# Context-cluster block: norms by transposed squares, value parts as bf16 views, bands scaled by ScalarE

**Profile.** The page is one execution under the profiler, slowest core; times in us unless marked ns, Lnnn a source line. Parts: engine busy times, 40 slices in busy tenths (PEclk is TensorE's granted clock), DMA queues, the critical chain, the costliest instruction groups (busy, mean ns, idle before and its releaser), DMA issues.

```text
span 4747.4 us, 141619 instructions
## 1 busy us (share of the span) xinstructions
PE 4436.3 (93%) x51792; PEld 4259.2 (90%) x51792; DVE 3599.6 (76%) x7894; ACT 3326.7 (70%) x8843; POOL 3219.1 (68%) x3519
## 2 busy tenths in 40 slices
PE   2888999999999999999999999999999999999992
PEld 2788999999999999999999999999999999999982
DVE  5766778887887878887788878887788777777763
ACT  5766677777777777777777767777777776666652
POOL 2555666676777777777777767777777777777762
PEclk8999999999999999999999999999999999999996
DMA  5544455586877778777777767777678776666668
GB/s 182 126 100 110 113 121 129 136 189 165 186 189 186 181 169 189 184 189 178 174 189 181 190 164 182 190 186 187 162 187 191 186 167 145 155 150 156 155 153 261
DMA packets 1823073, 798.83 MB, mean 168 GB/s; under 512 B 1629216, under 2 KB 1629616, under 8 KB 1822384
## 3 DMA queue, kind: packets, MB, share of 16 engines
q1 hardware_dynamic: 1822384, 789.77, 68.7%
HBM read 395.15 MB, written 260.05 MB: 138 GB/s over the span
## 4 chain that ended last, share of the span: by engine, by line
PE 70%; POOL 13%; issue 6%; POOLq 4%; ACT 3%; DMA 2%; SPq 1%; DVE 1%; ACTq 0%; DVEq 0%
PE bank L1136 48%; PE bank L1302 8%; PE bank L1244 6%; PE bank L1289 4%; POOL xl L722 3%; PE bank L1275 3%; POOL vals L729 2%; POOL dl L736 2%; POOL vpart L676 2%; POOL fin L682 2%; DMA out<-fin 1%; DMA chunk<-x 1%; ACT xh L874 1%; ACT ysq L865 1%; POOLq L579 0%
## 5 line engine op out<-in xcount | busy, mean ns | idle before, releaser
L722 POOL TENSOR_TENSOR xl<-xr,xh 128x512 fp32r<-128x512 f32 x512 | 654.7, 1279 | 584.4 <-ACT xh L874 569.9
L729 POOL TENSOR_TENSOR vals<-vals,vpart 128x528 f32<-128x528 f32 x512 | 614.8, 1201 | 519.2 <-ACT vpart L915 519.1
L1036 DVE TENSOR_TENSOR gath<-bank,mv 128x512 f32<-128x512 f32 x503 | 347.9, 692 | 622.9 <-PE bank L1244 622.0
L1021 DVE TENSOR_REDUCE rank<-bank 128x8 f32<-128x512 f32 x1024 | 694.8, 690 | 94.4 <-PE bank L1136 81.5
L849 ACT ACTIVATE yh<-bank,bpf 128x256 fp32r<-128x256 f32 x1024 | 428.4, 469 | 364.6 <-PE bank L1136 363.7
L1136 PE MATMUL bank<-xh,wph 128*128 128x256 f32 x2048 | 583.8, 285 | 92.7 <-POOL xl L722 58.8
L1046 DVE TENSOR_TENSOR hot<-bank,rank 128x512 bf16<-128x512 f32 x1024 | 655.6, 682 | 0.0
L676 POOL TENSOR_TENSOR vpart<-vals,vpart 128x528 bf16<-128x528 f32 x512 | 611.6, 1194 | 64.6 <-ACT vpart L843 64.5
L736 POOL TENSOR_TENSOR dl<-dsq,dh 128x512 fp32r<-128x512 f32 x503 | 649.6, 1291 | 6.6 <-ACT dsq L917 6.4
L889 ACT ACTIVATE dh<-bank 128x512 fp32r<-128x512 f32 x503 | 299.8, 596 | 481.8 <-PE bank L1275 481.5
L1136 PE MATMUL bank<-ch,yh 128*128 128x256 f32 x2048 | 620.9, 303 | 0.0
(11 more groups left out here) (204 smaller groups left out, 13241.6 us busy)
## 6 DMA issues: line engine op xcount, KB each, us to landing
xr<-x SPq DMA_DIRECT2D x1024, 128.0 KB, 2.5
mixed<-xr SPq DMA_DIRECT2D x480, 256.0 KB, 2.6
chunk<-x SPq DMA_DIRECT2D x448, 256.0 KB, 3.9
fin<-mixed SPq DMA_DIRECT2D x448, 256.0 KB, 3.8
out<-fin SPq DMA_DIRECT2D x896, 128.0 KB, 3.4
xr<-x SPq DMA_DIRECT2D x64, 256.0 KB, 6.6
hot_t<-hot SPq DMA_TRANSPOSE x1024, 2.5
out<-hot_t SPq DMA_DIRECT2D x18, 512.0 KB, 6.0
```

Of the source, the lines that this page charges most:

```text
L722: pool.tensor_tensor(xl[:, G0 % 2], xr[:, G0 % SLOTS], xh[:, G0 % 2].bitcast(F32), ALU.subtract).then_inc(s_xl, 1)
L729: pool.tensor_tensor(vals[:, G2 % 2], vals[:, G2 % 2], vpart[:, 0], ALU.subtract).then_inc(s_r1, 1)
L1021: op = V.tensor_reduce(rank[:, t], sims[t], axis=AX.X, op=ALU.max)
L1036: V.tensor_tensor(g_out.rearrange("p (a c) -> p a c", c=CH) if J1 >= late and J1 % 2 else gath[:, :].rearrange("p (a c) -> p a c", c=CH), ...
```

**Starting point.**

| what | value |
|---|---|
| time, median of 3 | 4752.49 us (4750.89 to 4756.1) |
| profiled execution, span | 4747.4 us |
| TensorE busy | 4436.3 us (93%) |
| weight loads busy | 4259.2 us (90%) |
| VectorE busy | 3599.6 us (76%) |
| ScalarE busy | 3326.7 us (70%) |
| GpSimd busy | 3219.1 us (68%) |
| DMA, mean | 168 GB/s |

**Task.**

```python
x = x + _L0(_gn(x), Wp, bp, Wm, bm, alpha, beta)     # group norm, then the cluster layer
x = x + _L1(_gn(x), w1, w2)                          # a gate per channel: a scale and an offset

# _L0: heads of 32 channels, regions of 64 x 64 pixels, 64 centres (8 x 8 means) per region
y = einsum('nchw,dc->ndhw', x, Wp) + bp              # 256 point and 256 value channels
nx = x_point / maximum(norm(x_point, axis=2), 1e-12) # the norm over a head's 32 channels
nc = c_point / maximum(norm(c_point, axis=2), 1e-12)
sim = sigmoid(alpha * einsum('mlc,msc->mls', nx, nc) + beta)
max_v, max_i = sim.max(axis=2), sim.argmax(axis=2)
agg = cat_c.at[idx].add(mv[:, None] * cat_x)         # cat_x: the values and a column of ones
agg = agg[:, :-1] / agg[:, -1:]
disp = mv[:, None] * agg[idx]
out = einsum('nchw,dc->ndhw', disp, Wm) + bm
```

**Change tried.** The diff, cut to its core (the removed lines of GpSimd's band scaling are shown; the choices of buffers for the last bands are left out):

- The four ysq blocks of 128x128 are transposed by TensorE into bank 0 (512 columns), and VectorE adds each run of 32 columns, then takes the maximum with the floor.
- The three bf16 parts are no longer tiles: vtop is a view of the upper halves of the float32 words of vals, with a stride of two bf16 elements. ScalarE's two conversions go away, and the parts are cut off rather than rounded. vals has five slots.
- ScalarE scales the bands, ahead of ysq in its order, instead of GpSimd.
- The raw projection weights have no tile of their own; ws is loaded again for each image and scaled in place.
- Two unused tiles of 64 bytes per partition, and a new order of the tiles, shift where in SBUF the tiles begin.
- zero is smaller and is broadcast; mv has 20 slots instead of 24.

```diff
@@ -29,7 +29,7 @@
 HOTS = 18
 CHUNKS = 4
 FIRST = 12
-SIGS = 24
+SIGS = 20
 
 
 def upto(index, each=1):
...
@@ -117,25 +117,29 @@
         xl = sb("xl", [P, 2, K, PX], F32R)
         yh = sb("yh", [P, M, PX], F32R)
         yl = sb("yl", [P, M, PX], F32R)
+        dh = sb("dh", [P, M, PX], F32R)
+        dl = sb("dl", [P, M, PX], F32R)
         ysq = sb("ysq", [P, M, PX])
         hot = sb("hot", [P, 2, TILES, HS], BF16)
         hot_t = sb("hot_t", [P, HOTS, KT, PX], BF16)
         mv = sb("mv", [P, SIGS, TILES, HEADS])
-        vals = sb("vals", [P, 2, TILES, HEADS, CH + 1])
-        vpart = sb("vpart", [P, 3, TILES, HEADS, CH + 1], BF16)
+        other_line = sb("other_line", [P, 16])
+        vals = sb("vals", [P, 5, TILES, HEADS, CH + 1])
+        vtop = vals[:, :, :, :, :].rearrange("p q t h c -> p q t (h c)").bitcast(BF16).rearrange(
+            "p q t (h c e) -> p q t h c e", h=HEADS, e=2)[:, :, :, :, :, 1]
+        REST2 = 2
         rank = sb("rank", [P, TILES, HEADS])
+        norm2 = sb("norm2", [P, TILES * HEADS])
         rnorm = sb("rnorm", [P, TILES * HEADS])
         lnn = sb("lnn", [P, TILES * HEADS])
         zarg = sb("zarg", [P, 2, TILES * HEADS])
         ez = sb("ez", [P, 2, TILES * HEADS])
-        zero = sb("zero", [P, KT * AGG], BF16)
-
+        zero = sb("zero", [P, 1, P], BF16)
+
+        other_line2 = sb("other_line2", [P, 16])
         gath = sb("gath", [P, TILES * HEADS * CH])
         dsq = sb("dsq", [P, M, PX])
-        dh = sb("dh", [P, M, PX], F32R)
-        dl = sb("dl", [P, M, PX], F32R)
-
-        wraw = sb("wraw", [P, K, 2 * C])
+
         ws = sb("ws", [P, K, 2 * C])
         wph = sb("wph", [P, K, 2 * C], F32R)
         wpl = sb("wpl", [P, K, 2 * C], F32R)
...
@@ -329,6 +334,14 @@
 
         second = [vals[:, 0].rearrange("p t h c -> p (t h c)")[:, 0:TILES * HEADS * CH], ysq, xh[:, 0], xl[:, 0], bank[1]]
         sets = [(gath, dsq, dh, dl, bank[6]), second]
+
+        def whole(G):
+
+            return 0 if G % 2 == 0 else 4
+
+        def rest1(G):
+
+            return 1 if G % 2 == 0 else 3
 
         def weighted_set(J):
             return sets[J % 2 if J >= late else 0]
...
@@ -442,9 +457,17 @@
             for u in range(FIRST, min(N * UNITS, UNITS + CHUNKS)):
                 load_chunk(u)
 
+            def load_weights(n):
+                sp.wait_ge(s_wpl, upto(2 * n - 1))
+                sp.wait_ge(s_cq, upto(n - 1))
+                sp.dma_start(ws[:, :, :], wp_t.rearrange("(k p) d -> p k d", p=P)).then_inc(s_wagain, 16)
+
             for i in range(STEPS):
                 if on(i - 3):
                     transpose_hot(i - 3)
+                for n in range(1, N):
+                    if i == PER * n - 20:
+                        load_weights(n)
                 if AHEAD <= i + AHEAD < NG:
                     load_x(i + AHEAD)
                 if on(i - ADD) and i - ADD < NG - 2 * GROUPS:
...
@@ -672,16 +692,10 @@
             for i in range(STEPS):
                 G0, G2, G3, J1 = i, i - 2, i - 3, i - GATHER
                 if on(G3):
-                    pool.wait_ge(s_v2, upto(G3))
-                    pool.tensor_tensor(vpart[:, 2], vals[:, G3 % 2], vpart[:, 1], ALU.subtract).then_inc(s_v3, 1)
-                for n, b in scale_at(i):
-                    u = n * BANDS + b
-                    pool.wait_ge(s_ab, upto(n))
-                    pool.wait_ge(s_fin[u % 2], upto(u // 2, 32))
-                    for k in range(K):
-                        op = pool.tensor_scalar(fin[:, u % 2, :, k], fin[:, u % 2, :, k], scale[n % 2][:, k:k + 1],
-                                                offset[n % 2][:, k:k + 1], ALU.mult, ALU.add)
-                    op.then_inc(s_scaled, 1)
+                    pool.wait_ge(s_r1, upto(G3))
+                    pool.wait_ge(s_agg, upto(G3 - 1))
+                    pool.tensor_tensor(vals[:, REST2], vals[:, rest1(G3)], vtop[:, rest1(G3)],
+                                       ALU.subtract).then_inc(s_v3, 1)
                 for n, link in fold_at(i):
                     if link == 0:
                         pooled_blocks(n)
...
@@ -725,8 +739,11 @@
                     if (i - half) % PER == 0 and PER <= i - half < NG:
                         weights_low((i - half) // PER, half)
                 if on(G2):
-                    pool.wait_ge(s_v1, upto(G2))
-                    pool.tensor_tensor(vals[:, G2 % 2], vals[:, G2 % 2], vpart[:, 0], ALU.subtract).then_inc(s_r1, 1)
+                    pool.wait_ge(s_vs, upto(G2))
+                    pool.wait_ge(s_vm, upto(G2))
+                    pool.wait_ge(s_agg, upto(G2 - 2))
+                    pool.tensor_tensor(vals[:, rest1(G2)], vals[:, whole(G2)], vtop[:, whole(G2)],
+                                       ALU.subtract).then_inc(s_r1, 1)
                 if on(J1):
                     pool.wait_ge(s_dh, upto(J1))
                     pool.wait_ge(s_o, upto(before(J1)))
...
@@ -776,12 +793,11 @@
             def fold_weights(n):
                 act.wait_ge(s_rstdn, upto(n))
                 act.wait_ge(s_wml, 1)
-                if n:
-                    act.wait_ge(s_wpl, upto(2 * n - 1))
+                act.wait_ge(s_wagain, upto(n - 1, 16))
                 for k in range(K):
                     nc.scalar.activation(mcol[:, k].rearrange("p (a b) -> p a b", b=CH), hsum[:, :, :], ACT.Identity,
                                          scale=0.0, bias=gst1[:, k, 0:1])
-                    op = nc.scalar.activation(ws[:, k], wraw[:, k], ACT.Copy, scale=rstd1[:, k:k + 1])
+                    op = nc.scalar.activation(ws[:, k], ws[:, k], ACT.Copy, scale=rstd1[:, k:k + 1])
                 op.then_inc(s_ws, 1)
 
             def centres(n):
...
@@ -837,10 +853,7 @@
             centres_high(0)
 
             for i in range(STEPS):
-                G0, G1, G2, G3, J1, J3 = i, i - 1, i - 2, i - 3, i - GATHER, lagged(i, ADD)
-                if on(G3):
-                    act.wait_ge(s_r1, upto(G3))
-                    nc.scalar.activation(vpart[:, 1], vals[:, G3 % 2], ACT.Copy).then_inc(s_v2, 1)
+                G0, G1, G2, J1, J3 = i, i - 1, i - 2, i - GATHER, lagged(i, ADD)
                 if on(G1):
                     b = bpf[:, G1 // PER % 2]
                     act.wait_ge(s_yp, upto(G1))
...
@@ -859,6 +872,14 @@
                 R = (i - 19) // GROUPS
                 if (i - 19) % GROUPS == 0 and 0 <= R < 4 * N:
                     hold_totals(R)
+                for n, band in scale_at(i):
+                    u = n * BANDS + band
+                    act.wait_ge(s_ab, upto(n))
+                    act.wait_ge(s_fin[u % 2], upto(u // 2, 32))
+                    for k in range(K):
+                        op = nc.scalar.activation(fin[:, u % 2, :, k], fin[:, u % 2, :, k], ACT.Identity,
+                                                  scale=scale[n % 2][:, k:k + 1], bias=offset[n % 2][:, k:k + 1])
+                    op.then_inc(s_scaled, 1)
                 if on(G1):
                     act.wait_ge(s_n2, upto(G1 - 1))
                     for m in range(M):
...
@@ -874,9 +895,10 @@
                     nc.scalar.activation(xh[:, G0 % 2], xr[:, G0 % SLOTS], ACT.Copy).then_inc(s_xh, 1)
                 if on(G2):
                     act.wait_ge(s_mv, upto(G2))
-                    act.wait_ge(s_v3, upto(G2 - 2))
-                    nc.scalar.activation(vals[:, G2 % 2, :, :, CH:CH + 1].rearrange("p t h o -> p (t h) o"),
-                                         mv[:, G2 % SIGS].rearrange("p t (h o) -> p (t h) o", o=1), ACT.Copy)
+                    act.wait_ge(s_agg, upto(G2 - 2))
+                    nc.scalar.activation(vals[:, whole(G2), :, :, CH:CH + 1].rearrange("p t h o -> p (t h) o"),
+                                         mv[:, G2 % SIGS].rearrange("p t (h o) -> p (t h) o", o=1), ACT.Copy
+                                         ).then_inc(s_vm, 1)
                 if on(J1):
                     act.wait_ge(s_dt, upto(J1))
                     act.wait_ge(s_o, upto(before(J1)))
...
@@ -908,11 +930,6 @@
                 R = (i + CENTRE_LEAD) // GROUPS
                 if (i + CENTRE_LEAD) % GROUPS == 0 and R < 4 * N and R % 4:
                     centres_high(R)
-                if on(G2):
-                    act.wait_ge(s_vs, upto(G2))
-                    act.wait_ge(s_agg, upto(G2 - 1))
-                    act.drain()
-                    nc.scalar.activation(vpart[:, 0], vals[:, G2 % 2], ACT.Copy).then_inc(s_v1, 1)
                 if on(J1):
                     nc.scalar.activation(d_all[:, :, :], d_bank[:, :].rearrange("p (m f) -> p m f", m=M), ACT.Copy
                                          ).then_inc(s_dh, 1)
...
@@ -1080,7 +1097,7 @@
                 if on(G2):
                     dve.wait_ge(s_mv, upto(G2))
                     dve.wait_ge(s_v, upto(G2))
-                    V.tensor_tensor(vals[:, G2 % 2, :, :, 0:CH].rearrange("p t h c -> p (t h) c"),
```

(48 more changed lines are left out.)

**Forecast.** TensorE, busy 93%, sets the pace; with a band, the loop through the norms does. About 104 us from some 415 steps, 45 us from the first 95 and 25 us slack give 4752 - 175 = 4577 us; predicted 4575, range 4450 to 4690.

**After the run.** Change in run time: +1.8%.

| | before | after |
|---|---|---|
| time, median | 4751.69 us (4 runs) | 4838.67 us (4838.35 to 4842.94, 4 runs) |
| ratio | | 1.018, 95% interval 1.0168 to 1.0192 |
| profiled span | 4747.4 us | 4837.0 us |

The kernel became 87 us slower. The forecast was 175 us faster, and the time lies outside the range.

What follows compares the result with a forecast made beforehand.

Steps and rivals of the forecast that it cites:

- A step with a band takes 8.6 us: Loop from yh through band, ysq, yl, reduction and rnorm to the next y: about 8.6 us, every second step from about 95.
- The reduction and rnorm take 1.0 us together.: In the band step's loop, VectorE's new 128x512 reduction (about 0.69 us) plus rnorm were given 1.0 us.
- The band takes 1.2 us, the next y 1.6 us.: Loop terms: two ScalarE band passes of about 0.63 us each between yh and ysq; next y with its latency, 1.6 us.
- TensorE's own step falls by 0.58 us.: On TensorE, eight narrow square-sum passes (1.04 us a step) give way to four transposes (0.46 us): 297 us over 512 steps.
- In a step without a band TensorE's 7.95 us holds.: Where no band is scaled, TensorE's own work sets the step at 7.95 us; the mean with band steps is 8.3 us.
- ScalarE and GpSimd do not limit.: ScalarE loses two passes into vpart and GpSimd loses the bands; neither was to limit.
- The strided bf16 views cost TensorE nothing.: TensorE reading the strided bf16 views should cost it nothing.
- 45 us come off in the first 95 steps, and 25 us of slack carry over.: 0.5 us off most of the first 95 steps, some 45 us; 25 us added for slack carried from step to step.
- The strongest way to slower: rnorm comes late behind chunk sums and bands: 9.2 us with a band, 8.3 without, 4830 us; slower had chance 0.09.

**Why the prediction was wrong.**

Two effects made the kernel slower, and each costs more than the whole loss of 87 us. The main one is a stall that the prediction did not have. The new maximum over the summed squares reads and writes SBUF (rnorm from norm2), and when it starts while GpSimd runs an instruction, it ends only when that instruction has ended: 541 ns on the mean against 172 ns before, 0.17 or 0.18 us with GpSimd idle. It stands on the loop by which TensorE may write the next y. With the sums written to PSUM, so that the maximum reads PSUM, and nothing else changed, rnorm took 174 ns and the kernel 4689.88 us: the stall costs 149 us. Without it the change is 1.3% faster than before. The second effect is the place of the bands on ScalarE, ahead of the squares of y: moved behind the chunk squares, they let the kernel run in 4723.81 us, 115 us less. With both effects taken out it took 4546.22 us.

The Trainium skill, "SBUF — State Buffer", section "Who interferes with whom", says that VectorE in a two-port mode and GpSimd take a shared pair of ports for a whole instruction, that whoever issues first holds the other back, that tensor_scalar can enter such a mode, and that tensor_reduce on trn2 never contends. "VectorE: DVE Perf Modes", section "Why PSUM operands drop a tier", also of the Trainium skill, says that an operand in PSUM rules the two-port mode out. The trace agrees: rnorm from SBUF ends 0.02 to 0.03 us behind GpSimd's instruction in the two steps shown, and from PSUM it is never held. The reduction of the chunks, SBUF to SBUF, is not held either: 425 of 448 began while GpSimd ran, and none took over 0.69 us. Which mode rnorm ran in stands in no row; that the stall hangs on SBUF against PSUM is shown by the run, that the ports do it is what the Trainium skill says.

Point by point, with what the prediction said, in short, first. A step is the distance between two passes into yh, the high part of y; ysq are the squares of y, yl is its low part.

- **"A step with a band takes 8.6 us: yh to ysq 1.31, the band 1.2, ysq 0.87, yl to rnorm 2.6, the reduction and rnorm 1.0, next y and its latency 1.6."** The order was read rightly. The step took 9.53 us where a chunk was summed too (152 of 209 band steps), and its parts were (medians) 2.73 us from yh to ysq, 0.85 to yl, 2.64 to the reduction, 1.48 to the end of rnorm and 1.83 to the next yh.
- **"The reduction and rnorm take 1.0 us together."** This is the step that failed: 1.48 us. With the sums in PSUM the same stretch took 0.89 us, and that band step 8.95 us, so the term was large enough but for the stall. I had taken rnorm's price from a row in which it read PSUM, and the change moved its source to SBUF.
- **"The band takes 1.2 us, the next y 1.6 us."** Both too small, by 0.22 us and 0.23 us. Two band passes hold ScalarE for 1.51 us in the step shown.
- **"TensorE's own step falls by 0.58 us."** Nearly right where VectorE had no chunk to sum: with the stall away the step without a band went from 8.35 us to 7.81 us, and with a chunk from 8.36 us to 7.96 us (medians). The gain was there, and the stall used it up: 8.34 us in the changed kernel, with a chunk or without.
- **"In a step without a band TensorE's 7.95 us holds."** Wrong because of the stall: 8.34 us. That it was 7.96 us with the sums in PSUM is in part luck: the 7.95 came from one step of 8.53 us, where the median was 8.36 us.
- **"ScalarE and GpSimd do not limit."** By busy time right (62% and 56%), by order not. Moving the bands behind the chunk squares, still on ScalarE, took the kernel from 4838.67 us to 4723.81 us; putting them on GpSimd gave 4718.76 us. This price of the place, 115 to 120 us, comes with the new norm stage: with the norms back on TensorE and the bands ahead of ysq the kernel took 4757.13 us, as before. It also needs the sum of a chunk in the same step: a band step without one took 8.34 us in the changed kernel.
- **"The strided bf16 views cost TensorE nothing."** Held: 215 ns a matmul against 211 ns.
- **"45 us come off in the first 95 steps, and 25 us of slack carry over."** With the stall away the first 96 steps took 19 us less than before (838.8 us against 857.8 us between passes into yh); no such slack showed. In the changed kernel they took 869.0 us, 11 us more than before, with a single band in them; with the sums in PSUM these were the 838.8 us, so the stall alone outweighs the gain there.
- **"The strongest way to slower: 9.2 us with a band and 8.3 without, 4830 us."** The total came, 4838.67 us; slower had a chance of 0.09. It named the right wait, y for rnorm, and rightly that a chunk sum and a band together make rnorm late. It had no stall in rnorm itself, and with the stall taken out the steps were 8.95 and 7.96 us. So the nearness of its total is in part luck.

The forecast would have been too low without the stall too: 4690 us were measured so, against 4577 us. The gain in the first 96 steps was 26 us short, the 25 us of slack did not come, and the rest, some 60 us, is missing in the later steps: there a step with a band and a chunk took 8.95 us and not 8.6, and the gain was counted from 8.53 us, where the median step before took 8.36 us.

With both the stall and the early band removed the kernel took 4546.22 us (bands later) or 4555.80 us (bands on GpSimd), 4.4% and 4.1% under before. Taking the 297 us that TensorE was to save from the 4752 us of before gives 4455 us; why the kernel does not come so low stays open. TensorE still waits 66.9 us for rnorm and 65.2 us for xl, the low part of x, with the bands later.

**What to carry to other kernels.**

When a change moves an operand of a short VectorE instruction from PSUM to SBUF, its old duration is no price for the new one: look at what GpSimd runs at that moment, and keep the operand in PSUM when the instruction stands on the critical loop. When a change shortens the engine that sets the pace and lengthens another, add up the loop through the shared buffer from start to start, with the waits between, and ask what stands ahead in the order of each engine on it; a pass that had slack before can be on the loop after. Where two effects sit in one loop, undo each alone and both together.

**What was not expected of the hardware.**

- A 128x16 float32 maximum, SBUF to SBUF, is held when GpSimd runs an instruction at its start: 440 of 447 ended within 0.07 us of the end of GpSimd's instruction. All 512 took 174 to 1261 ns, 582 ns at the median; the same with its input in PSUM takes 174 ns on the mean, GpSimd running or not.
- The reduction of 512 columns of PSUM into the first 16 columns of the same bank takes 684 ns, against 676 ns into SBUF.
